# Where GpSimd issues the row gathers and scatter-adds of a tile in a mixture-of-experts layer

### Which function is being tuned?

```python
x = x + attn(layernorm(x), W_qkv, W_proj, b_proj)      # x: 4 x 4096 x 1024, linear attention
x = x + ffn(layernorm(x), router_w, up_w, down_w)

def ffn(x, router_w, up_w, down_w):                    # 8 experts, 4 for each token, D 1024, H 4096
    weights = softmax(x @ router_w)
    topk_weights, topk_indices = top_k(weights, 4)
    topk_weights = topk_weights / topk_weights.sum(-1)
    h = gelu(einsum('bsd,edh->bseh', x, up_w))
    out = einsum('bseh,ehd->bsed', h, down_w)
    return sum(topk_weights * take(out, topk_indices))
```

### Which lines change?

In the loop over the tiles, GpSimd used to issue, once tile i-1 had ended, the rows of tile i+2 and the scatter-add of tile i-1, and then the four weight parts of tile i+1. Now it issues the weight parts 0 and 1 of tile i+1 first (part 1 waits for the end of tile i's up phase), then the rows and the scatter-add, and then the parts 2 and 3. The rows of tile 1 are asked for behind part 0 of tile 1 instead of ahead of the loop.

```diff
             for w in range(4):
                 pool_wc(0, w)
-            pool_rows(1)
             for i in range(NTILE):
+                if i + 1 < NTILE:
+                    pool_wc(i + 1, 0)
+                    if i == 0:
+                        pool_rows(1)
+                    pool_wc(i + 1, 1)
+
                 if i + 2 < NTILE:
                     pool_rows(i + 2)
                 if i > 0:
...
                     pool_scatter(i - 1)
                 if i + 1 < NTILE:
-                    for w in range(4):
-                        pool_wc(i + 1, w)
+                    pool_wc(i + 1, 2)
+                    pool_wc(i + 1, 3)
             pool_scatter(NTILE - 1)
```

### What does the profiler show before the change?

How to read it: one execution, slowest core, us unless ns; L and a number is a source line. 1 busy time by engine, 2 the same in 40 slices (tenths; PEclk the granted TensorE clock), 3 DMA queues, 4 the chain that set the end, 5 groups by cost and what they waited for, 6 DMA issues and landing times.

```text
span 2682.8 us, 42894 instructions; the slowest of 8 cores (2589.3 to 2682.8 us)
## 1 busy us (share of the span) xinstructions
PE 2501.7 (93%) x18081; PEld 1630.7 (61%) x18081; DVE 466.3 (17%) x938; ACT 509.3 (19%) x903; POOL 354.4 (13%) x308
## 2 busy tenths in 40 slices
PE   7999876399999999999999999999999999999997
PEld 3555333276667666766676667666766676667664
DVE  4332356710001000100110010001000100110010
ACT  2333432211111111211121112111211111111111
POOL 0000000021112111211121111112111211121110
PEclk9999997699999999999999999999999999999998
DMA  7222335311154115411631173117211721172111
GB/s 245 72 64 86 126 118 165 114 32 25 21 181 134 24 21 198 117 24 20 212 103 24 20 222 93 24 21 236 79 24 21 251 64 24 21 267 48 25 22 26
DMA packets 54905, 242.55 MB, mean 90 GB/s; under 512 B 23616, under 2 KB 23744, under 8 KB 48192
## 3 DMA queue, kind: packets, MB, share of 16 engines
q0 software_dynamic: 39168, 174.15, 23.2%
q1 hardware_dynamic: 15552, 65.68, 7.5%
HBM read 741.48 MB, written 51.90 MB: 296 GB/s over the span
## 4 chain that ended last, share of the span: by engine, by line
PE 90%; DVE 3%; issue 2%; another core or an unknown queue 2%; ACT 1%; DMA 1%; DVEq 0%; SPq 0%; POOL 0%; ACTq 0%; POOLq 0%
PE ps L522 38%; PE ps L545 37%; PE ps L361 8%; PE ps L386 2%; PE ps L435 1%; PE ps L498 1%; ACT hT L751 1%; DMA wkv<-wkvH 1%; PE ps L345 1%; PE ps L370 1%; DVE xr L836 0%; DVE oneh L950 0%; PE ps L485 0%; DMA xg<-yscr,tok 0%
## 5 line engine op out<-in xcount | busy, mean ns | idle before, releaser
L522 PE MATMUL ps<-xT,ww 128*128 128x256 bf16 (+1 forms) x10240 | 1058.0, 266 | 55.3 <-ACT hT L751 33.9
L522 PEld LDWEIGHTS ps<-xT,ww 128*128 128x128 bf16 x10240 | 932.9, 100 | 175.2 <-issue 70.7
L545 PE MATMUL ps<-ww,hT 128*128 128x512 bf16 x4608 | 1001.1, 379 | 0.0
L545 PEld LDWEIGHTS ps<-ww,hT 128*128 128x128 bf16 x4608 | 450.6, 98 | 534.9
L751 ACT ACTIVATE hT<-ps 128x512 bf16<-128x512 f32 x576 | 341.7, 597 | 1790.1 <-PE ps L522 1696.5
L1284 POOL DMA_INDIRECT ww<-wffn,wrowc x160 | 162.1, 1013 | 1694.4 <-PE ps L545 886.5
L1152 DVE TENSOR_SCALAR ob<-ps,red 128x512 f32<-128x512 f32 x144 | 98.5, 745 | 1110.7 <-PE ps L545 1110.7
L1136 DVE COPY xT<-ps 128x1024 bf16<-128x1024 bf16 x72 | 46.8, 687 | 797.0 <-PE ps L498 797.0
L1266 POOL DMA_INDIRECT xg<-yscr,tok x72 | 75.7, 1051 | 548.8 <-DVE tok L1013 529.3
L361 PE MATMUL ps<-wkv,xnT 128*128 128x512 bf16 x512 | 120.1, 388 | 7.0 <-DMA wkv<-wkvH 7.0
L1298 POOL DMA_INDIRECT outx<-ob,tok x72 | 116.4, 1617 | 72.0 <-DVE ob L1152 53.4
(11 more groups left out here) (146 smaller groups left out, 606.7 us busy)
## 6 DMA issues: line engine op xcount, KB each, us to landing
xr<-xin SPq DMA_DIRECT2D x48, 512.0 KB, 4.1
ww<-wffn SPq DMA_DIRECT2D x16, 1024.0 KB, 9.5
outx<-xr SPq DMA_DIRECT2D x16, 512.0 KB, 3.5
wkv<-wkvH SPq DMA_DIRECT2D x4, 1024.0 KB, 15.7
yscr<-xn SPq DMA_DIRECT2D x16, 256.0 KB, 4.4
ww<-wffn,wrowc POOLq DMA_INDIRECT x160
wq<-wqH SPq DMA_DIRECT2D x1, 2048.0 KB, 27.3
wp<-wpH SPq DMA_DIRECT2D x1, 2048.0 KB, 33.6
```

The costliest lines, as they stand in the source:

```text
L522: li = nc.tensor.matmul(ps[4 + m % 2][:, hh * wd:(hh + 1) * wd], wg(g, cc * 512 + hc * 128, cc * 512 + (hc + 1) * 128), xT[i % 2][:, cc * ...
L545: li = nc.tensor.matmul(ps[2 * th + dh][:, 0:512], hT[:, (4 * g + hc) * wd + th * 128: (4 * g + hc) * wd + (th + 1) * 128], wg(8 + g, hc * ...
```

### How fast was the old version?

| | us |
|---|---|
| median of 3 runs | 2718.71 |
| lowest, highest | 2684.72, 2745.51 |
| the profiled execution | 2684.34 |
| its span, slowest core | 2682.8 |
| TensorE matmuls busy | 2501.7 (93%) |
| GpSimd busy | 354.4 (13%) |
| matmuls of the up phase, L522, busy | 1058.0 |
| matmuls of the down phase, L545, busy | 1001.1, with 0.0 idle before them |

### Did it help?

Run time went down by 3.1%.

The kernel after takes 2607.55 us (median of 4 runs, 2606.95 to 2608.85); the kernel before, of which there are now 4 runs as well, 2702.53 us (2684.72 to 2745.51). The ratio is 0.9685, with a 95% interval of 0.9635 to 0.9736: 3.15% faster, about 85 us. In some executions of every kernel here the cores of one die run at a lower clock and the time is some per cent longer; all ratios leave these executions out, and so this one isn't the ratio of the two medians. The prediction was 2690 us, 2645 to 2724.

The account below looks back on a forecast made before the run. The prediction took TensorE to bound the kernel where the change acts: 50.1 us of waits, less 19 us that stay, leaves 31, less 3 for tile 0 is 28; 2718.7 - 28 is about 2691, predicted as 2690 us, range 2645 to 2724.

Parts of the forecast that it names:

- within 2%: The whole kernel: a time within 2% of the one before, chance 0.81; faster by over 2% had 0.15, slower 0.04.
- The place: First microseconds of a tile's up phase: TensorE's gaps stand there, 33.9 us waiting for ScalarE's hT, 16.2 us for nothing shown.
- the cause of the gaps: Up phase's start: instructions arrive late behind the data of row gathers and scatter-adds; waits of 50.1 us in all.
- the gaps at the seven changes of expert: Tile starts where the weight gather fills the DMA engines: gaps of about 2.66 us each, 19 us in all, stay.
- the sum: Up phase: 50.1 us of waits, 19 us of them staying, leaves 31 us; less 3 us for tile 0, net 28 us.
- The first tile: Tile 0: tile 1's rows are asked for only in mid up phase and waited for a little, 3 us lost.
- the feared way to slower: Changes of expert: last weight gather 10 us late behind rows and scatter-adds, seven times, 70 us more, about 2761 us.
- The base: The whole kernel before the change: 2718.7 us, from which the forecast gain of 28 us was taken off.

### Why was the prediction wrong?

The prediction had the sign and not the size: it forecast a gain of 28 us, "within 2%". The ratio of 0.9685 makes it about 85 us, the two medians differ by 2702.53 - 2607.55 = 95 us, and the two profiled executions by 2684.34 - 2608.85 = 75.5 us.

**The place was right.** The prediction said that the gaps stand in the first microseconds of the up phase, that they go when rows and scatter-adds are issued in the down phase, and that the down phase takes them without loss. The up phase's matmuls waited 55.3 us before and 1.1 us after, and the down phase's busy time went from 1001.1 to 1002.0 us.

**Step that failed: the cause of the gaps.** The prediction read them as instructions arriving late behind the data of the row gathers and scatter-adds. **The main cause is the train of transfers that GpSimd issues, not their bytes.** With rows and scatter-adds issued as before but moving next to nothing, the kernel took 0.9995 (0.9942 to 1.0047) of the time of before, with TensorE busy 0.69 of 2 us while the DMA engines were at 0.04. On one die, TensorE and ScalarE fall behind in an up phase while GpSimd issues five transfers in one unbroken train of 7.2 us (a part of the weights, two row gathers, two scatter-adds). With the row gathers alone taken out of that train the ratio was 0.9698, with the scatter-adds alone taken out 0.9787, and with both left in the up phase but in two trains of three transfers one execution took 2617.31 us and another 2644.88, and the idle time was 15.9 us instead of 55.3. With the whole train shifted to the middle of the up phase little was gained (0.9959) and the gaps moved along. The Trainium skill ("DMA: Bandwidth & Descriptors", section "SWDGE vs HWDGE vs iDMA", under "SWDGE descriptor pipeline") says that GpSimd computes the descriptors of such a transfer in software and writes them to rings in SBUF before a DMA engine moves a byte; the trace agrees in so far as a transfer that moves nothing takes GpSimd as long as a real one (1.56 us for either scatter-add). That the writing of descriptors is what holds the others up wasn't tried by itself.

**What is late is TensorE's signal to ScalarE.** ScalarE's timeline of the kernel before on core 1, around the train that GpSimd issued from 902.23 to 909.42 us:

```profile
905.21 0.60 ACT L751 ACTIVATE hT<-ps 128x512 bf16<-128x512 f32 x1 [1.26 <-PE ps L522]
909.69 1.09 ACT L751 ACTIVATE hT<-ps 128x512 bf16<-128x512 f32 x2 [3.88 <-PE ps L522]
```

The up phase's matmuls come in groups, and after each group TensorE raises a semaphore (a counter) on which ScalarE's GELU waits. Two groups ended at 906.70 and 908.44 us by the trace (which models the ends of matmuls), but their semaphore updates are recorded at 909.61 and 909.77, just behind the end of the train; the median delay of all groups is 0.01 us. On cores 0 to 3 of the kernel before, 47 to 62 of some 570 such updates are over 0.7 us late, and each of their groups ended while GpSimd was issuing; on cores 4 to 7 there are two, of 0.8 us at most. After the change there is none on any core. Instructions that arrive late don't explain this gap: between 902.2 and 911 us all DMA packets of the core belong to GpSimd's queue, and none fetches instructions.

The listing shows why the up phase pays. Its groups alternate between two buffers of PSUM, the memory into which TensorE writes (`ps[4 + m % 2]`), and TensorE starts group m only when ScalarE has read group m-2, so a signal that is late by more than the slack of a group stops it. In the down phase TensorE needs only the hT that ScalarE made in the up phase, and weights. Signals are late or have no update of their own there too (9 to 16 on each of cores 0 to 3 of the kernel after, all while GpSimd issues, none on cores 4 to 7), but no next group of matmuls waits for them.

**Step that failed: the gaps at the seven changes of expert, where new weights are fetched, were said to stay, 19 us in all, because the weights fill the DMA engines there.** They went. After the change TensorE is busy 5.00 of 5 us in an up phase with the DMA engines at 0.99. The same wrong reading of the cause stands behind it: full DMA engines and gaps met at one time because the train was issued then.

**Step that failed: the sum held the waits alone (50.1 us).** The matmuls that did run were slower too: those of the up phase were busy 1058.0 us before and 1023.9 after, 34.1 us that the sum didn't have. Part of this is the clock that falls after a gap. An estimate from the mean granted clocks, (1 - 0.968) x 2682.8 = 86 us lost before and (1 - 0.974) x 2607.3 = 68 us after, puts 18 us on it; what the rest is stays open. The kernel before, core 1, the gap of above and what follows (start and end, length, busy of PE, PEld, DVE, ACT, POOL, clock, DMA share, GB/s):

```profile
908.00:910.00 2.00, 0.44 (x5) 0.15 (x2) 0.00 (x0) 0.31 (x1) 1.42 (x1) 1.00 1.01 115
910.00:915.00 5.00, 4.57 (x27) 3.42 (x28) 0.00 (x0) 1.38 (x3) 0.00 (x0) 0.66 0.89 165
915.00:920.00 5.00, 5.00 (x48) 4.48 (x47) 0.00 (x0) 1.79 (x3) 0.00 (x0) 1.00 0.00 0
```

TensorE had been busy 0.44 of 2 us; then the granted clock was 0.66 over 5 us, between its two levels of 1.2 and 2.4 GHz, with 27 matmuls instead of 48. The Trainium skill ("TensorE: Matmul & The Clock Gate", section "Part 1: The HAM clock gate") has the clock depend on how busy TensorE has recently been, at 4/8 or 8/8; the stretch at 0.66 fits a mixture of the two.

**What the forecast overlooked in the profile it had.** Four cores of the kernel before ended at 2589.3 to 2597.2 us with equal work and no gap in an up phase, while the other four took 2645.5 to 2682.8. The first four show what the kernel takes without these gaps: 2682.8 less 2597.2 is 86 us, three times the forecast. Only the slowest core's gaps were counted.

**Two terms were right in kind and too large.** The first tile was given 3 us, because the rows of the second are asked for later. One new wait appears there, of 1.0 us at 560.0 us; the long wait for rows, 19.5 us after, is the one for the first tile's rows and was there before (17.8 us on core 1, 18.6 on core 5). And the feared way to slower, that weights come late behind the rows and scatter-adds, exists and is small: 5.8 us in 6 waits on core 5, 1.8 us at most, not 70.

**The base.** The range was set around a median of 2718.7 us, of three widely scattered times; with the fourth the median was 2702.53, which is 16 of the 82 us between 2690 and 2607.55.

### What carries over to other kernels?

Look at every core before pricing a change: where equal cores differ, the fast ones show what is to be had, and a trace of one of each shows where. When GpSimd issues many indirect transfers, look whether TensorE's gaps end where its train ends (most did here, within 2 us), and break the train or move it to a phase in which TensorE doesn't hand over to another engine group by group. To tell bytes from issuing, put the indices out of bounds: everything is issued as before and next to nothing moves. Whether more PSUM buffers between TensorE and ScalarE would hide the delay wasn't tried.

### What did the runs show of the hardware?

- On one die, a train of five indirect transfers issued by GpSimd (7.2 us) in an up phase delayed TensorE's semaphore updates until about its end, and TensorE stood still for up to 2.7 us at once in the kernel before; without the data of rows and scatter-adds the time was the same (ratio 0.9995). One gap with the train in the middle of the up phase lasted 5.04 us, 4.05 of them behind the train's end; why isn't known. Two trains of three with a break of 5.34 us or more cost less than a third of the idle time, 15.9 against 55.3 us in all.
- In every trace that has the long train in an up phase, it shows on the cores of one die: die 0 in the kernel before and in the run in which only the weights moved, die 1 with the train in the middle of the up phase and with only the scatter-adds' data left out, which ran on another chip than the one in which only the weights moved. The other die's cores, with the same train, waited 1.3 us at most for ScalarE or for nothing that shows. Why one die and not the other stays open, as does the path by which the train delays an update.
- The down phase, with the same train in it, was busy 0.9 us longer in 40 tiles and waited 5.8 us for weights. By the listing its matmuls need only weights and what ScalarE made in the up phase; a down phase with such waits, or an up phase with longer matmuls, wasn't tried.
